# Relu attention: row sums as four 32-column products, joined by ScalarE copies and a GpSimd addition

## What was changed

The row sums of two key tiles (d) and two heads (r) are four products with 32 columns of ones each, one on each quarter of the columns of the array. The even and the odd key tiles of one head are summed apart, on neighbouring blocks of 32 partitions. ScalarE copies each block to where its neighbour stands (`swapped`, four copies of 32x512), GpSimd adds the two (`totals`), and Ln and Exp follow at t = 8 instead of 4, the multiplication at t = 10 instead of 8.

```diff
-            for d in range(2):
-                for r in range(2):
-                    i = e.matmul(self.bank(7)[64 * r:64 * r + 64, :], self.one[:, 0:64],
+            for r in range(2):
+                for d in range(2):
+                    q = 64 * r + 32 * d
+                    i = e.matmul(self.bank(7)[q:q + 32, :], self.one[:, 0:32],
                                  self.ws[:, 2 * (x % 2) + d, r * 512:(r + 1) * 512],
-                                 start=(t + d == 0), stop=(t + d == NT - 1), tile_position=(0, 64 * r))
+                                 start=(t == 0), stop=(t == NT - 2), tile_position=(0, q))
...
-                if t == 4 and g:
+                if t == 2 and g:
+                    self.swapped(e, g - 1)
+                if t == 8 and g:
                     self.inverse(e, own, g - 1)
...
-        e.wait_ge(sem("a_uu"), g + 1)
-        if g >= 2:
-            e.wait_ge(sem("g_oT"), g - 1)
+        e.wait_ge(sem("g_tot"), g + 1)
         rs = self.rs[:, g % 2, :]
-        own.done(e.activation(rs, self.uu[g % 3][:, 512:1024], AF.Ln, bias=self.eps[:, 1:2]))
+        own.done(e.activation(rs, rs, AF.Ln, bias=self.eps[:, 1:2]))
...
-            if t == 8 and g:
+            if t == 2 and g:
+                self.totals(e, g - 1)
+            if t == 10 and g:
                 self.normed(e, g - 1)
...
+    def swapped(self, e, g):
+        sem = self.sem
+        e.wait_ge(sem("a_uu"), g + 1)
+        if g >= 2:
+            e.wait_ge(sem("g_oT"), g - 1)
+        uu, rs = self.uu[g % 3][:, 512:1024], self.rs[:, g % 2, :]
+        for q in (0, 32, 64, 96):
+            o = q + 32 if q % 64 == 0 else q - 32
+            e.activation(rs[q:q + 32, :], uu[o:o + 32, :], AF.Copy).then_inc(sem("a_sh"), 1)
+
+    def totals(self, e, g):
+        sem = self.sem
+        e.wait_ge(sem("a_sh"), 4 * (g + 1))
+        rs = self.rs[:, g % 2, :]
+        e.tensor_tensor(rs, rs, self.uu[g % 3][:, 512:1024], ALU.add).then_inc(sem("g_tot"), 1)
```

More of the change, by code:

```diff
@@ L502, in front_scalar @@
         self.taken(e, 31)
+        self.swapped(e, 31)
         self.inverse(e, own, 31)
@@ L1320, in ffn_gpsimd @@
         e.dma_start(self.wo[:, :, :], dr["wo_f0"].rearrange("(k p) c -> p k c", p=128)).then_inc(sem("d_wo0"), 16)
+        self.totals(e, 31)
         self.normed(e, 31)
```

## The computation

```python
def kernel_func(q, k):
    scores = jnp.einsum('bhqd,bhkd->bhqk', q, k) / jnp.sqrt(jnp.asarray(HD, q.dtype))
    w = jax.nn.relu(scores)
    return w / (jnp.sum(w, axis=-1, keepdims=True) + KERN_EPS)
...
attn = kernel_func(q, k)                     # 16 heads of width 64, 2048 x 2048 scores
out = jnp.einsum('bhqk,bhkd->bhqd', attn, v)
out = out.transpose(0, 2, 1, 3).reshape(Bx, Sx, D)
y = x + (out @ w_out + b_out)                # then a layer norm with gamma and beta
```

## Where the time went without the edit

| | |
|---|---|
| time, median of 3 runs (lowest, highest) | 2508.69 us (2418.7, 2520.54) |
| the profiled execution | 2416.02 us, span of its slowest core 2414.4 us |
| row-sum products (L325), first and last | 213.8 to 732.7 us from the start |
| busy from 265 to 350 us (85 us) | TensorE 77.3, VectorE 60.8, ScalarE 62.3, GpSimd 29.8 us; granted clock 1.00 |
| relu on VectorE (L406) | 256 of 1223 ns |
| relu on ScalarE (L494) | 256 of 1021 ns |
| copy of banks 6 and 7 (L517), ScalarE | 1019 ns each, one per head pair |
| Ln (L526), ScalarE | 713 ns each, one per head pair |
| multiplication by the inverse (L605), GpSimd | 1267 ns each, one per head pair |

### One profiled run, no edit

One profiled execution on the slowest core, in us unless ns is written; L12 is line 12 of the kernel. 1 busy time (PEld: TensorE's weight loads), 2 busy tenths in 40 slices (PEclk: granted clock), 3 DMA queues, 4 the chain that ended last, 5 costly groups with the idle time before them and its releaser, 6 DMA issues.

```text
span 2414.4 us, 42966 instructions; the slowest of 8 cores (2396.9 to 2414.4 us)
## 1 busy us (share of the span) xinstructions
PE 2148.4 (89%) x13552; PEld 1000.7 (41%) x13552; DVE 1425.5 (59%) x1989; ACT 1041.0 (43%) x1503; POOL 609.7 (25%) x544
## 2 busy tenths in 40 slices
PE   4999899888786567999999999999899899899876
PEld 2443333333233233554454454444445455454322
DVE  3434766666564656666666665666666666665345
ACT  2324766666563323444444343344345444443201
POOL 0000334435444434122212312312311321310100
PEclk9999999999997668999999999999999999999988
DMA  9414756656834127445225347476432432423796
GB/s 197 135 55 104 224 166 170 173 151 169 222 99 112 62 73 172 99 110 186 90 85 156 106 118 194 131 156 173 120 115 76 139 117 97 147 66 107 231 319 215
DMA packets 113078, 340.31 MB, mean 141 GB/s; under 512 B 12512, under 2 KB 23136, under 8 KB 112864
## 3 DMA queue, kind: packets, MB, share of 16 engines
q1 hardware_dynamic: 93168, 300.86, 39.5%
q0 software_dynamic: 19696, 36.70, 9.3%
HBM read 277.75 MB, written 79.69 MB: 148 GB/s over the span
## 4 chain that ended last, share of the span: by engine, by line
PE 73%; DMA 8%; DVE 7%; issue 6%; ACT 4%; POOL 1%; DVEq 0%; ACTq 0%; SPq 0%; POOLq 0%
PE psum L876 20%; PE psum L893 12%; PE psum L858 6%; PE psum L320 5%; PE psum L283 4%; PE psum L300 4%; PE psum L325 4%; PE psum L797 3%; PE psum L818 3%; DMA arena<-scr_c_w 3%; PE psum L276 2%; PE psum L968 2%; DMA arena<-arena 2%; PE psum L309 2%; DMA arena<-x 2%
## 5 line engine op out<-in xcount | busy, mean ns | idle before, releaser
L876 PE MATMUL psum<-arena 128*128 128x512 bf16 x2816 | 635.5, 384 | 27.3 <-DMA arena<-scr_c_w 27.2
L876 PEld LDWEIGHTS psum<-arena 128*128 128x128 bf16 x2816 | 275.4, 99 | 358.3 <-issue 47.9
L406 DVE TENSOR_SCALAR arena<-psum 128x1024 bf16<-128x1024 f32 x256 | 312.8, 1223 | 127.3 <-PE psum L300 122.9
L893 PE MATMUL psum<-arena 128*128 128x512 bf16 x1408 | 352.8, 389 | 17.3 <-DVE arena L1082 10.6
L494 ACT ACTIVATE arena<-psum 128x1024 bf16<-128x1024 f32 x256 | 259.9, 1021 | 166.8 <-PE psum L300 166.8
L1283 ACT ACTIVATE arena<-psum,arena 128x512 f32<-128x512 f32 x176 | 120.6, 685 | 464.4 <-PE psum L876 463.4
L1228 ACT ACTIVATE arena<-psum,arena 128x640 bf16<-128x640 f32 (+4 forms) x256 | 186.2, 728 | 292.2 <-DVE arena L1002 289.4
L1082 DVE SCALAR_TENSOR_TENSOR arena<-psum,arena 128x512 bf16<-128x512 f32 x176 | 131.2, 749 | 286.4 <-PE psum L876 202.1
L1049 DVE TENSOR_TENSOR arena<-arena,psum 128x512 f32<-128x512 f32 x256 | 175.6, 687 | 142.7 <-PE psum L893 141.2
L1002 DVE TENSOR_REDUCE arena<-psum 128x1 f32<-128x640 f32 (+4 forms) x256 | 189.0, 738 | 42.7 <-PE psum L803 29.0
L320 PE MATMUL psum<-arena 128*64 128x512 bf16 x1024 | 171.6, 400 | 27.4 <-ACT arena L517 21.0
(11 more groups left out here) (119 smaller groups left out, 2528.4 us busy)
## 6 DMA issues: line engine op xcount, KB each, us to landing
arena<-scr_c_w SPq DMA_DIRECT2D x176, 512.0 KB, 4.1
arena<-w_f SPq DMA_DIRECT2D x88, 512.0 KB, 6.4
scr_s_z<-arena SPq DMA_DIRECT2D x60, 512.0 KB, 3.4
arena<-scr_s_z SPq DMA_DIRECT2D x60, 512.0 KB, 6.0
scr_c_w<-arena SPq DMA_DIRECT2D x88, 256.0 KB, 4.6
arena<-x SPq DMA_DIRECT2D x32, 512.0 KB, 10.1
arena<-scr_s_xn SPq DMA_DIRECT2D x32, 512.0 KB, 4.7
scr_s_xn<-arena SPq DMA_DIRECT2D x16, 512.0 KB, 4.1
```

The costliest lines, as they stand in the source:

```text
L406: e.tensor_scalar(self.ws[:, ns % 4, :], self.bank(2 * (u % 3), 2), 0.0, None, ALU.max).then_inc(sem("v_it"), 1)
L876: i = e.matmul(self.bank(b + 1 - side), self.w1[:, J % 3, side, k, :], self.hT[:, g % 2, k, :], start=(k == 0), stop=(k == KT - 1))
L893: i = e.matmul(self.bank(6 + k % 2), self.h4[:, (n - 1) % 2, j, (k // 2) * 128:(k // 2) * 128 + 128], self.w2[:, G_AT[grp] + j, (k % 2) * ...
```

## Timing with the edit

The edit cost 1.1% of the run time.

The change makes the kernel slower by about 1.1%: the ratio to the kernel before is 1.0113, 95% interval 1.0099 to 1.0127, which is 27 us on 2416 us.

The account below looks back on a forecast made before the run. The prediction took TensorE to set the pace between bursts of ScalarE work in the attention stage. From 2416 us it took 36 saved and added 50 lost, about 2430 us, range 2385 to 2475.

Parts of the forecast that it names:

- A copy costs its columns, not its 32 partitions: ScalarE's four copies of 512 columns: some 0.55 to 0.6 us each, 2.3 us per head pair.
- The burst of copies: ScalarE's 2.3 us of copies right after the third score tile should hold TensorE 1.8 us per head pair.
- the old work at its end: The old ScalarE burst, copy of the sums then Ln and Exp, should hold TensorE 0.3 us more per head pair.
- A projection hides most of the burst: In 12 head pairs, 3.6 us of TensorE projection work hides most of the copies, leaving 0.7 us lost each.
- forecast loss of 50 us: ScalarE's added work over all head pairs: 20 x 2.1 + 12 x 0.7 = 50 us lost.
- TensorE sets the pace: Attention stage between ScalarE bursts: two key tiles fall from 1.52 to about 1.38 us, saving 36 us over 32 head pairs.
- the extra change of tile shape: On TensorE, one more shape change per two key tiles takes back an estimated 0.07 to 0.1 us.
- The sum: Whole kernel: 2416 - 36 + 50, about 2430 us; chances 0.08 faster, 0.75 within 2%, 0.17 slower.
- The last head pair: At the end of the attention stage, the last head pair adds 2 us.
- GpSimd off the path: The GpSimd addition of the row sums costs nothing, unless a late queue holds ScalarE at the inverse.

## Afterwards

### Why the prediction was right about the loss and wrong about the gain

**The main cause.** The kernel became 27 us slower (ratio 1.0113), some 13 us gained and 40 lost. The loss: ScalarE, which applies the relu to every other score tile in order, does four copies in a row behind the third score tile, 2.58 us, and TensorE runs out of score banks and waits 1.88 us. With one copy of 128 partitions in place of the four of 32, and all else of the change kept, the kernel took 0.9981 of the time before. With the copies, addition and late inverse but the old 64-column products it took 1.0132. Below, the time of a head pair is that from one end copy of banks 6 and 7 to the next, and a plain one has no projection.

**A copy costs its columns, not its 32 partitions: right.** 0.55 to 0.6 us were forecast; 627 ns was measured for 32x512 and 633 for 128x512. The Trainium skill, "ScalarE: Activation LUTs", section "What ACT_TABLE_LOAD costs", gives one element per cycle and lane and 186 ns + 0.833 ns per column with immediate operands, an estimate of 612 ns for 512 columns. The trace agrees within 4%.

**The burst of copies holds TensorE 1.8 us in a plain head pair, the old work at its end 0.3 more, 2.1 in all: right.** It takes 13.3 us with the 32-column products alone (no copies, no addition) and 15.4 with the copies, 2.1 us more. The two key tiles with the copies took 3.47 us instead of 1.50, and those with Ln and Exp 2.38 instead of 2.24.

**A projection hides most of the burst, 0.7 us left: nearly.** All was hidden: head pairs with one take 18.9 us with and without the copies, TensorE being busy with 3.6 us of projection while ScalarE copies. The forecast loss of 50 us thus stands against about 40 (531.8 less 492.1 us in the stage; 2447 less 2405 in all): some 32 for the three further copies, about 6 for one copy, the addition and the later inverse. Of the 20 plain head pairs counted the first has no copies to make.

**TensorE sets the pace, so each pair of key tiles falls from 1.52 to about 1.38 us, 36 us over 32 head pairs: this step failed.** The 32-column products alone brought 13 us (2405 us against 2419). First, the best case was a little smaller: the four sums take 0.33 us instead of 0.53, but the extra change of tile shape adds 0.09 to the value products, 0.46 to 0.55, and the pair comes to 1.42 us. That is 0.10 us gained, where 0.14 was forecast. The Trainium skill, "TensorEngine Tiling (Array Packing)", section "Key Properties", says that a change of tiling mode drains TensorE; the 0.09 us fit that. Second, and this is most of it, not every pair gets there. Of the eight pairs of a plain head pair three take 1.42 us and three take 1.50, as their second score tile waits for ScalarE's relu to free its bank: as soon as TensorE got faster, the round of three bank pairs between it and the evicting engines set the pace. Such a pair gains 0.02 us. The pair with the end copy still gains 0.09 us (2.38 to 2.29), the one with Ln and Exp nothing (2.22 and 2.24). What is left is 0.4 us per plain head pair (13.7 to 13.3) and 0.3 in one with a projection (19.2 to 18.9), where I had counted 8 x 0.14 = 1.1. The Trainium skill, "TensorEngine Tiling (Array Packing)", section "PSUM Bottleneck", warns that after a fourfold speedup of TensorE by tiling the PSUM copy may become the bottleneck; here the relu on the score banks did so when a pair had become 0.10 us shorter.

**The sum.** Forecast: 36 gained, 50 lost, 14 us slower. Measured: 13 gained, about 40 lost, 27 us slower. The kernel became slower, as forecast, and 2447 us lies in the range, but the forecast change was half the measured one, since the gain was counted at nearly three times what it is. That it was not further off is partly luck: the loss was counted 10 us too high, and the two errors pull against each other.

**Gain and loss do not add up freely.** The products gain 13 us without the copies, and with them hardly anything: the stage takes 534.0 us with the copies on the old products and 531.8 with them on the new.

**The last head pair, 2 us, named but left out of the sum.** From the last end copy to the end of its multiplication on GpSimd it takes 11.1 us instead of 8.2, 2.9 us more. ScalarE waits 4.6 us there for the addition, which GpSimd takes up only behind other work.

**GpSimd off the path: right up to the last head pair, by little margin.** In the 31 head pairs before it, on no core did ScalarE wait for the addition. When the addition stood at t = 8, behind two weight casts, ScalarE waited 12.4 us once; with one copy in place of four, and so shorter head pairs, it waited 4.6 us once on the slowest core.

**Not foreseen, and small.** The clock fell to 0.59 behind the new wait. The nine plain head pairs of core 3 that take longer than the usual 15.4 us all hold a stretch of low clock and come to 6 us in all; but the kernel before has 4 us of the same kind. With 28 idle products put into that wait the clock stayed at 1.00 there, the stage took about 5 us less, and the total did not improve (1.0117).

### What to carry to other kernels

Count a saving on TensorE only in those pairs where TensorE sets the pace after the saving: work out the round trip through the score banks at the new pace, not at the old one. Work put on an engine that also evicts PSUM cost here not its busy time but what its longest run of consecutive instructions outlasted the banks ahead: 0.63 us was hidden, 2.58 us cost 2.1. Splitting an operation by partitions multiplied its time on ScalarE (four copies of 627 ns for one of 633), and spreading the pieces made the wait smaller only until the engine had no gap left.

### What the runs showed that was not expected

- Four products of 32 columns run truly at once, on four different moving tiles in the kernel (0.33 us to the next kind of product). 28 idle ones in a row, on the same moving tile, took 1.68 us, which is 0.40 for the last four and 0.21 for each four before.
- Copies in a row started 0.65 us apart with a duration of 0.63 (2.58 us for four), without overlap, whereas two relus in a row took 1.94 us at 1.02 each, overlapping by 0.1.
- A wait of 1.88 us of TensorE was followed by a granted clock of 0.59 over the next 4.15 us. In the kernel with 64-column products the wait of 1.67 us at the same place was followed by 4 us at 1.00. A low clock did not always cost time: in that kernel five plain head pairs of core 3 hold one, and they take the same 15.7 us as the others.
